# Five of the first pair's eight score tiles get their row maxima in the last four chunks of the first feed-forward part, by halves in the down product's bank, and the chunk loop is written out

## The chip, the cores and the metric

One Trainium2 chip, one of its cores. The time is the device time of one execution in microseconds (us), lower is better. Compared is the median of the runs of the changed kernel with that of the kernel before.

## What is computed

The reference, cut to what matters:

```python
x = x + 0.5 * ffn(layernorm(x), w_gate, w_up, w_down)      # (4, 1024, 128), hidden 384
x = x + attention(layernorm(x), Wq, Wk, Wv, memory, memory_norm, memory_weight)
x = x + 0.5 * ffn(layernorm(x), w_gate, w_up, w_down)
# attention: 16 query heads and 8 key heads of width 8, so 4 * 8 = 32 pairs of
# (batch, key head) with two query heads each
scores = einsum('bsnd,btnd->bnst', q4, k4) * scale
a_dot = einsum('bnst,btnd->bsnd', softmax(scores), v4)
a_mem = (elu(q) @ memory) / (elu(q) @ memory_norm)
out = a_dot * (1 - w) + a_mem * w
```

The softmax needs, for each of the 1024 query rows of a pair and each of the two query heads, the maximum over 1024 keys before the exponentials can be taken.

## The kernel before

The program is written by hand, one instruction list for each engine, ordered among each other by semaphores alone. Each engine takes its list strictly in order, so a wait holds up everything behind it on that engine.

**First part (`phase1`).** 4096 rows go through in eight chunks of 512 (c = 0 to 7). One pass of `phase1` for chunk c works on several chunks at once. On TensorE it is: gate and up products of hidden blocks 1 and 2 of chunk c (`ffn_up`, L859 and L860), transposes of chunk c+1 (`ffn_transpose`, L848), the memory product of chunk c-2 (`memory_product`, L895 and L896), block 0 of chunk c+1 (`ffn_up`), transposes of c-1 (`proj_transpose`, L877), the down product of c (`ffn_down`, L870, into the bank `y_b`), and the q, k and v products of c-1 (`proj`, L884 to L887). VectorE does `ffn_hidden` (gated L655, hid L658) for each block, `memory_read` (L706 to L713), `ffn_moments` of c+2 (L619, L623), the residual that reads `y_b` (`ffn_residual`, L668), `proj_residues` (L690 to L694), `proj_moments`, `proj_elu` (L700). ScalarE does tanh (L540), copies `x_t` (L533) and `xn_t` (L544), normalises (L514) and evicts q, k and v. In ScalarE's list the copy `x_t` of c+1 stands between tanh of block 1 and tanh of block 2. `chunk_loop` runs chunks 2 to 5 (and the pair before the first) as a hardware loop `Fori`, the rest written out.

q and k of a chunk are spilled to HBM by `spill` (SyncE's list, L279 and L282) and come back as operands of one pair by `load_pair` (six transfers, L269 and L273). The operands of pair 0 need chunks 0 and 1 alone; `load_pair(0, 0)` is issued in SyncE's pass for chunk 6.

**Row maxima.** `max_scores` (L919) puts the scores of 128 queries of one head against 1024 keys into a tensor `wide` of two banks, by two matmuls of 512 columns; `row_maxima` (L738) reduces the 1024 columns to one negated maximum in `m_neg` and then releases `wide` (semaphore `a_used`). There are two `wide` tensors, one for each head, and they are the same banks that `ffn_up` writes, so the maxima of a pair begin only after the last hidden block. A pair has 8 tiles (st) of 128 queries by 2 heads: 16 wide maxima. `first_scores` and `first_maxima` do those of pair 0, and then tiles 0 to 3 (`LEAD`) of pair 1, between the remains of the first part. When all of pair 0 are there, GpSimd splits them into bf16 parts (`split_max`), VectorE transposes them (`turn_max`, L752), a transfer (`m_to_operand`) puts them into the operand of q, and the first score product of the attention (`scores`, L954) may start. In TensorE's list it stands behind the scores of tile 3 of pair 1.

**Attention and second feed-forward part** follow; the order there is not changed.

Of the kernel before, what the change touches and what calls it, by code (L numbers as in the profile page):

```python
# [21 lines left out]
P = 128  # L22
# [8 lines left out]
TILES = S // P  # L31
# [8 lines left out]
LEAD = 4  # L40
LN_EPS = 1e-5
# [13 lines left out]
def build(nc, x, wq, wk, wv, memory, memory_norm, memory_weight, wg_t, wu_t, wd_t, out):  # L55
# [10 lines left out]
    with ctx:  # L66
# [50 lines left out]
        m_neg = sb("m_neg", [P, 2, GROUP, TILES])  # L117
        m_hi, m_mid = sb("m_hi", [P, GROUP, TILES], bf16), sb("m_mid", [P, GROUP, TILES], bf16)
# [41 lines left out]
        loaded = [sem(f"loaded{s}") for s in range(SLOTS)]  # L160
        a_ready, a_used, m_split, m_turned, m_in = (
# [32 lines left out]
        def chunk_loop(eng, body):  # L194


            for pair in (-1, 0):
                body(pair, 0)
                body(pair, 1)
            with eng.Fori(1, CHUNKS // 2 - 1) as pair:  # L200
                body(pair, 0)
                body(pair, 1)
            body(CHUNKS // 2 - 1, 0)
            body(CHUNKS // 2 - 1, 1)
# [27 lines left out]
        def quarter(q):  # L232

            return GROUP - 1 - q // 2, q % 2

# [14 lines left out]
        def _(sp):  # L250
# [106 lines left out]
        def _(pool):  # L357
# [63 lines left out]
            phase1(CHUNKS // 2, 1)  # L421

            def split_max(K, par):

                wait_alone(pool, a_used, at(2 * TILES, K, 2 * TILES))
# [32 lines left out]

            wait_alone(pool, v_sb, CHUNKS)
            values(0, 0)  # L460
            split_max(0, 0)
# [153 lines left out]
        def _(dve):  # L615
# [118 lines left out]
            def row_maxima(K, par, st, heads=range(GROUP)):  # L734

                for g in heads:
                    dve.wait_ge(a_ready, at(2 * TILES, K, 2 * st + g + 1))
# [25 lines left out]
            def phase1(pair, h):  # L763
# [3 lines left out]
                do(lambda *c: ffn_hidden(f1, *c, 1), pair, h, 0)  # L767
                do(lambda *c: ffn_hidden(f1, *c, 2), pair, h, 0)
                do(memory_read, pair, h, -2)
                if isinstance(pair, int) and 2 * pair + h == CHUNKS - 1:  # L770
                    first_maxima(0, 2)
                if not (isinstance(pair, int) and pair < 0):
                    do(lambda *c: ffn_moments(f1, *c), pair, h, 2)
                do(lambda *c: ffn_hidden(f1, *c, 0), pair, h, 1)
                do(lambda *c: ffn_residual(f1, *c), pair, h, 0)
                do(proj_residues, pair, h, -1)
                do(proj_moments, pair, h, 0)
# [9 lines left out]
            first_maxima(2, 4)  # L787
            memory_read(*before)
            first_maxima(4, 6)
            proj_residues(*last)  # L790
            first_maxima(6, 8)
            proj_elu(*last)
            first_maxima(8, 10)
            memory_read(*last)
            first_maxima(10, 2 * TILES)
            for st in range(LEAD):
                row_maxima(1, 1, st)
                if st == 0:
                    turn_max(0)
# [40 lines left out]
        def _(pe):  # L840
# [68 lines left out]
            def max_scores(it, u, J, n, st, q):  # L909
# [5 lines left out]
                if half == 0 and not (isinstance(K, int) and K == 0 and st == 0):  # L915

                    pe.wait_ge(a_used, at(2 * TILES, K, 2 * st + g - 1))
# [3 lines left out]
                if half == 1:  # L921
                    i.then_inc(a_ready, 1)

# [5 lines left out]
            def phase1(pair, h):  # L929
                do(lambda *c: ffn_up(f1, *c, 1), pair, h, 0)  # L930
                do(lambda *c: ffn_up(f1, *c, 2), pair, h, 0)
                do(lambda *c: ffn_transpose(f1, *c), pair, h, 1)
                if isinstance(pair, int) and pair == 0 and h == 1:
                    pe.wait_ge(mem_loaded, 16 * 7)
                do(memory_product, pair, h, -2)
                do(lambda *c: ffn_up(f1, *c, 0), pair, h, 1)
# [104 lines left out]
```

## Time and profile before

| | us |
|---|---|
| median of 3 runs | 918.17 (912.25 to 925.78) |
| the profiled execution | 916.06, span 914.2 |
| TensorE busy in the span | 864.4 (95%) |
| VectorE busy | 788.4 (86%) |
| ScalarE busy | 652.3 (71%) |
| mean granted TensorE clock | 0.975 of 2.4 GHz |

The span is the time from the first to the last instruction. Chunks 0 to 7 take up to about 112 us, what lies between the last down product and the first score product of the attention (called the tail here) up to 154 us, the attention up to about 850 us. The busy share of an engine is an average over these stages and says little about any one of them; what counts for the change are the first 154 us.

### The profile page before, as it was taken

The page shows a single profiled execution, that of the slowest core. Times are in us where ns is not written, and L with a number is a line of the kernel's source. Part 1 is how long each engine was busy: PE and PEld are TensorE (multiplying, and loading weights), DVE is VectorE, ACT ScalarE, POOL GpSimd, SP SyncE. Part 2 cuts the span into 40 slices and gives each one's busy share as a digit, 9 for nine tenths or more (in the row PEclk, how much of TensorE's full clock was granted, in tenths as well). Part 3 has the DMA queues.
Part 4 walks back from the last instruction along what each step waited for, and adds up shares of the span by engine and source line. Part 5 has one row for each costly group of instructions (what it writes and reads, how often), then busy time and mean ns, then how long its engine had stood idle before and what let it go on. Part 6 is the DMA issues. An engine that isn't in the chain of part 4 may idle for free.

```text
span 914.2 us, 21120 instructions
## 1 busy us (share of the span) xinstructions
PE 864.4 (95%) x7068; PEld 375.2 (41%) x7068; DVE 788.4 (86%) x1092; ACT 652.3 (71%) x1251; POOL 153.9 (17%) x529
## 2 busy tenths in 40 slices
PE   6999988999999989999999999999999999999997
PEld 4666654333333323333333333333333333333655
DVE  3777789999999979999999999999999999941765
ACT  3555521788888858888888878888888888887442
POOL 6243311011111101111111111111111111111220
PEclk9999985999999989999999999999999999999999
DMA  3224320000000000000000100000000000000011
GB/s 102 75 65 133 95 96 24 20 29 28 27 25 27 26 27 25 26 26 25 25 24 25 32 30 31 28 25 24 24 24 24 26 25 27 3 2 1 24 35 35
DMA packets 25185, 31.84 MB, mean 35 GB/s; under 512 B 2864, under 2 KB 17968, under 8 KB 25136
## 3 DMA queue, kind: packets, MB, share of 16 engines
q1 hardware_dynamic: 24448, 30.58, 10.7%
q10 hardware_dynamic: 688, 0.59, 0.3%
q8 instruction: 33, 0.54, 0.3%
q14 instruction: 16, 0.13, 0.1%
HBM read 21.73 MB, written 8.39 MB: 33 GB/s over the span
## 4 chain that ended last, share of the span: by engine, by line
PE 85%; DVE 9%; issue 4%; ACT 1%; DMA 0%; POOL 0%; DVEq 0%; ACTq 0%
PE bank L954 33%; PE bank L967 29%; DVE m_neg L738 5%; PE wide L859 5%; PE bank L870 5%; PE wide L860 4%; PE wide L919 4%; DVE o_s L761 2%; PE bank L884 1%; PE bank L895 1%; PE bank L885 1%; PE bank L887 1%; PE bank L848 1%; PE bank L877 1%; DMA x_n<-x 0%
## 5 line engine op out<-in xcount | busy, mean ns | idle before, releaser
L592 ACT ACTIVATE probs<-bank 128x512 f32<-128x512 f32 x1024 | 556.1, 595 | 151.8 <-PE bank L954 96.6
L738 DVE TENSOR_REDUCE m_neg<-wide 128x1 f32<-128x1024 f32 x512 | 606.5, 1208 | 30.7 <-PE wide L919 29.8
L954 PE MATMUL bank<-q_op,k_op 64*128 64x512 f32 x1024 | 389.0, 453 | 4.3 <-issue 4.3
L919 PE MATMUL wide<-k_op,q_op 60*128 60x512 f32 x1024 | 384.3, 459 | 5.0 <-DVE m_neg L738 4.8
L967 PE MATMUL bank<-probs,v 128*32 128x256 f32 x4096 | 329.2, 393 | 25.0 <-DVE o_s L761 25.0
L954 PEld LDWEIGHTS bank<-q_op,k_op 64*128 64x128 f32 x1024 | 157.2, 187 | 222.9 <-ACT probs L592 200.1
L967 PEld LDWEIGHTS bank<-probs,v 128*32 128x32 f32 x4096 | 81.8, 108 | 210.3 <-ACT probs L592 156.3
L919 PEld LDWEIGHTS wide<-k_op,q_op 60*128 60x128 f32 x1024 | 156.1, 190 | 21.9 <-DVE m_neg L738 19.2
L655 DVE SCALAR_TENSOR_TENSOR gated<-th,wide 128x512 f32<-128x512 f32 x48 | 32.6, 679 | 48.1 <-ACT th L540 47.8
L440 POOL COPY v<-v_all 128x72 f32 (+1 forms) x32 | 8.0, 251 | 316.5 <-PE bank L967 316.5
L540 ACT ACTIVATE th<-wide 128x512 f32<-128x512 f32 x48 | 28.5, 595 | 45.8 <-PE wide L860 45.7
L859 PE MATMUL wide<-x_t,w_f 128*128 128x512 f32 x96 | 51.9, 623 | 2.6 <-ACT x_t L533 2.2
L860 PE MATMUL wide<-x_t,w_f 128*128 128x512 f32 x96 | 49.9, 602 | 0.0
L870 PEld LDWEIGHTS bank<-w_f,hid 128*128 128x128 f32 x384 | 44.8, 192 | 5.5 <-issue 5.5
L870 PE MATMUL bank<-w_f,hid 128*128 128x128 f32 x384 | 45.6, 276 | 0.5 <-DVE hid L658 0.5
L448 POOL TENSOR_TENSOR r_mix<-r_sum,omw 128x16 f32<-128x16 f32 x32 | 7.1, 221 | 189.7 <-DVE r_sum L781 189.7
L514 ACT ACTIVATE x_hat<-x_n,rstd 128x128 f32<-128x128 f32 x64 | 27.0, 487 | 11.7 <-POOL rstd L395 11.7
L658 DVE TENSOR_TENSOR hid<-gated,wide 128x512 f32<-128x512 f32 x48 | 33.0, 687 | 1.6
L761 DVE STREAM_TRANSPOSE o_s<-bank 128x512 f32<-128x512 f32 x32 | 22.6, 706 | 11.6 <-PE bank L967 11.6
L752 DVE STREAM_TRANSPOSE m_rows<-m_parts 32x64 f32<-32x64 f32 x128 | 29.5, 231 | 2.8 <-POOL m_parts L436 1.4
L860 PEld LDWEIGHTS wide<-x_t,w_f 128*128 128x128 f32 x96 | 18.5, 193 | 23.5 <-issue 23.5
L550 ACT ACTIVATE q_p<-bank 128x512 fp32r<-128x512 f32 x8 | 4.8, 597 | 24.1 <-PE bank L884 24.1
(84 smaller groups left out, 407.8 us busy)
## 6 DMA issues: line engine op xcount, KB each, us to landing
q_op<-q_spill SPq DMA_DIRECT2D x64, 128.0 KB
k_op<-k_spill SPq DMA_DIRECT2D x128, 64.0 KB
q_spill<-q_p SPq DMA_DIRECT2D x8, 512.0 KB, 3.6
x_n<-x SPq DMA_DIRECT2D x8, 256.0 KB, 2.9
x_r<-x SPq DMA_DIRECT2D x8, 256.0 KB, 3.3
k_spill<-k_p SPq DMA_DIRECT2D x8, 256.0 KB, 4.2
out<-out_c SPq DMA_DIRECT2D x8, 256.0 KB, 2.3
q_op<-m_rows SPq DMA_DIRECT2D x64, 16.0 KB
```

The costliest lines, as they stand in the source:

```text
L592: act.activation(probs[:, i % 2, g, 4 * half:4 * half + 4, :].rearrange("p t s -> p (t s)"), t_b[(4 * i + q) % 3][:, :], ACT.Exp, scale=SM ...
L655: dve.scalar_tensor_tensor(gated[:, n % 2, :], th[:, n % 2, :], 1.0, gate_b[n % 2][:, :], ALU.add, ALU.mult).then_inc(f.gated, 1)
L658: dve.tensor_tensor(hid[:, h, k, :], gated[:, n % 2, :], up_b[n % 2][:, :], ALU.mult).then_inc(f.hidden, 1)
L738: dve.tensor_reduce(m_neg[:, par, g, st:st + 1], wide[g][:, :], AX.X, ALU.max, negate=True).then_inc(a_used, 1)
L752: i = dve.transpose(m_rows[:, :, SQ * b:SQ * b + SQ], m_parts[SQ * b:SQ * b + SQ, :, :, :].rearrange("p g a t -> p g (a t)"))
L761: dve.transpose(o_s[:, par, :, :, :].rearrange("p g t e -> p (g t e)"), pv_b[:, :]).then_inc(o_sb, 1)
L859: mm(gate_b[n % 2][:, :], w_f[:, 0, P * k:P * k + P], x_t[:, h, :], start=True, stop=True)
L860: mm(up_b[n % 2][:, :], w_f[:, 1, P * k:P * k + P], x_t[:, h, :], start=True, stop=True).then_inc(f.gu, 1)
L870: i = mm(y_b[:, P * m:P * m + P], hid[:, h, k, P * m:P * m + P], w_f[:, 2, P * k:P * k + P], start=(m == 0 and k == 0), stop=(m == TPC - 1 ...
L919: i = mm(wide[g][:, 512 * half:512 * half + 512], q_op[rows, slot, P * st:P * st + P], k_op[rows, slot, 512 * half:512 * half + 512], star ...
L954: mm(t_b[idx % 3][:, :], k_op[rows, u, P * i:P * i + P], q_op[rows, u, 512 * half:512 * half + 512], start=True, stop=True).then_inc(t_rea ...
L967: m = mm(pv_b[VPAD * b:VPAD * b + VPAD, CH // 2 * g:CH // 2 * g + CH // 2], v9[:, par, i, :], probs[:, i % 2, g, :, SQ * b:SQ * b + SQ], s ...
```

## The change

In the passes of chunks 4 to 7 TensorE and VectorE get five more steps each: `early_scores` computes the scores of 128 queries of one head against 512 keys into the bank `y_b`, and `early_maxima` reduces the 512 columns to a half maximum in the new tile `m_half`. 4 x 5 = 20 halves are tiles 0 to 4 of both heads of pair 0. There is one bank for them, so each `early_scores` waits for the maximum before it (`early_used`), the first of a chunk for the residual of the chunk before (`f1.res`), and `ffn_down` of the same chunk for the fifth maximum. After the last one `join_halves` reduces the pairs of halves to `m_neg`. The wide maxima of pair 0 that are left are 6 instead of 16. `load_pair(0, 0)` stands in SyncE's pass for chunk 4 instead of 6. `chunk_loop` is written out on the engines that use it. In the last pass `proj_moments` stands ahead of `proj_residues`, and in the tail the steps are put closer; GpSimd's `split_max(0, 0)` stands ahead of the memory addition of chunk 7.

```diff
+EARLY_FROM = 4
+EARLY_SLOTS = 5
+EARLY_TILES = (CHUNKS - EARLY_FROM) * EARLY_SLOTS // (2 * GROUP)
+EARLY_WIDES = GROUP * EARLY_TILES
...
-            for pair in (-1, 0):
+            for pair in range(-1, CHUNKS // 2):
                 body(pair, 0)
                 body(pair, 1)
-            with eng.Fori(1, CHUNKS // 2 - 1) as pair:
-                body(pair, 0)
-                body(pair, 1)
...
             for c in range(CHUNKS - 4, CHUNKS):
-                if c == CHUNKS - 2:
+                if c == EARLY_FROM:
                     sp.wait_ge(op_set, 2)
...
+            def early_maxima(pair, h, k):
+
+                for n in early_tiles(pair, h, k):
+                    st, g, half = early_tile(n)
+                    dve.wait_ge(early_ready, n + 1)
+                    dve.tensor_reduce(m_half[:, g, st, half:half + 1], y_b[:, :], AX.X, ALU.max
+                                      ).then_inc(early_used, 1)
+
+            def join_halves():
+
+                dve.wait_ge(early_used, 2 * GROUP * EARLY_TILES)
+                dve.tensor_reduce(m_neg[:, 0, :, 0:EARLY_TILES], m_half[:, :, :, :], AX.X, ALU.max, negate=True
+                                  ).then_inc(halves_done, 1)
...
+            def early_scores(pair, h, k):
+
+                for n in early_tiles(pair, h, k):
+                    st, g, half = early_tile(n)
+                    if n == 0:
+                        pe.wait_ge(loaded[0], LOADS * 16)
+                    if k == 0:
+                        pe.wait_ge(f1.res, at(2, pair, h))
+                    else:
+                        pe.wait_ge(early_used, n)
+                    rows = slice(HALF * g, HALF * g + MAXROW)
+                    mm(y_b[:, :], q_op[rows, 0, P * st:P * st + P], k_op[rows, 0, 512 * half:512 * half + 512],
+                       start=True, stop=True).then_inc(early_ready, 1)
...
+                for n in early_tiles(pair, h, EARLY_SLOTS - 1) if f is f1 else []:
+                    pe.wait_ge(early_used, n + 1)
```

TensorE's list in one pass of chunks 4 or 5 before, from block 2 of chunk c to the down product (wide is a pair of banks, bank4 to bank7 the single ones, bank5 is `y_b`):

```order
L859 MATMUL wide1<-x_t,w_f 128x512 [waits ffn1_hidden]
L860 MATMUL wide1<-x_t,w_f 128x512
...
L848 MATMUL bank4<-ident,x_hat 128x128 [waits v_sb]
...
L895 MATMUL bank6<-mem_s,q_elu 128x128 [waits k2_done,q2_done,q_elud]
...
L859 MATMUL wide0<-x_t,w_f 128x512 [waits ffn1_hidden]
L860 MATMUL wide0<-x_t,w_f 128x512
```

The same stretch and the rest up to the down product in the changed kernel (its lines: L896 and L897 are `ffn_up`, L885 the transposes of x_hat, L934 the memory product, L916 the transposes of xn_hat, L974 `early_scores`, L909 `ffn_down`):

```order
L974 MATMUL bank5<-k_op,q_op 128x512 [waits ffn1_res]
L896 MATMUL wide1<-x_t,w_f 128x512 [waits ffn1_hidden]
L897 MATMUL wide1<-x_t,w_f 128x512
L974 MATMUL bank5<-k_op,q_op 128x512 [waits early_used]
L885 MATMUL bank4<-ident,x_hat 128x128 [waits v_sb,ffn1_xhat]
...
L934 MATMUL bank6<-mem_s,q_elu 128x128 [waits k2_done,q2_done,q_elud]
...
L974 MATMUL bank5<-k_op,q_op 128x512 [waits early_used]
L896 MATMUL wide0<-x_t,w_f 128x512 [waits ffn1_hidden,ffn1_xt]
L897 MATMUL wide0<-x_t,w_f 128x512
L974 MATMUL bank5<-k_op,q_op 128x512 [waits early_used]
L916 MATMUL bank4<-ident,xn_hat 128x128 [waits xn_ready]
L916 MATMUL bank4<-ident,xn_hat 128x128 x3
L974 MATMUL bank5<-k_op,q_op 128x512 [waits early_used]
L909 MATMUL bank5<-w_f,hid 128x128 [waits ffn1_hidden,early_used,ffn1_res]
```

Between any two pieces of TensorE's work there is now a product that waits for VectorE. VectorE's list of the same pass in the changed kernel (L672 and L675 are `ffn_hidden`, L763 `early_maxima`, L723 to L730 `memory_read`, L636 and L640 `ffn_moments`, L685 the residual):

```order
L672 SCALAR_TENSOR_TENSOR gated<-th,wide0 128x512 [waits ffn1_th]
L675 TENSOR_TENSOR hid<-gated,wide0 128x512 [waits ffn1_gated]
L763 TENSOR_REDUCE m_half<-bank5 128x1 [waits early_ready]
L672 SCALAR_TENSOR_TENSOR gated<-th,wide1 128x512 [waits ffn1_th]
...
L763 TENSOR_REDUCE m_half<-bank5 128x1 [waits early_ready]
L723 RECIPROCAL r_den<-bank7 128x8 [waits am_ps]
...
L763 TENSOR_REDUCE m_half<-bank5 128x1 [waits early_ready]
L636 BN_STATS st6<-x_n 128x6 [waits xn_in1,ffn1_xhat]
...
L763 TENSOR_REDUCE m_half<-bank5 128x1 [waits early_ready]
...
L763 TENSOR_REDUCE m_half<-bank5 128x1 [waits early_ready]
L685 SCALAR_TENSOR_TENSOR x1_c<-bank5,x_r 128x512 [waits xm_done,xr_in1,ffn1_y]
```

Each of the five reductions stands behind a step that has its own wait: the first and second behind a tanh, the third behind the memory product, the fourth behind the moments, the fifth behind block 0 of the next chunk.

## Rows read from the trace of the kernel before

**Rows 1.** The page's chain that ended last, by engine.

```profile
PE 85%; DVE 9%; issue 4%; ACT 1%; DMA 0%; POOL 0%; DVEq 0%; ACTq 0%
```

**Rows 2.** Windows: length, busy PE, PEld, DVE, ACT, POOL (xcount), granted clock, DMA, GB/s.

```profile
78.36:91.81 13.45, 13.45 (x75) 8.92 (x74) 10.51 (x31) 7.97 (x20) 4.92 (x12) 1.00 0.42 128
112.40:154.30 41.90, 35.21 (x130) 20.17 (x129) 36.32 (x50) 6.80 (x20) 8.46 (x26) 0.69 0.19 62
```

**Rows 3.** Timeline of TensorE in chunk 5: start, us, operation.

```profile
78.36 1.08 PE L859 MATMUL wide<-x_t,w_f 128*128 128x512 f32 x2
...
81.84 0.60 PE L848 MATMUL bank<-ident,x_hat 128*128 128x128 f32 x4
...
83.99 1.10 PE L859 MATMUL wide<-x_t,w_f 128*128 128x512 f32 x2
...
86.22 2.84 PE L870 MATMUL bank<-w_f,hid 128*128 128x128 f32 x24
...
91.80 1.08 PE L859 MATMUL wide<-x_t,w_f 128*128 128x512 f32 x2
```

**Rows 4.** Timeline of VectorE in chunk 5.

```profile
81.79 0.69 DVE L655 SCALAR_TENSOR_TENSOR gated<-th,wide 128x512 f32<-128x512 f32 x1 [0.83 <-ACT th L540]
82.51 0.69 DVE L658 TENSOR_TENSOR hid<-gated,wide 128x512 f32<-128x512 f32 x1
...
84.32 0.69 DVE L658 TENSOR_TENSOR hid<-gated,wide 128x512 f32<-128x512 f32 x1
84.93 0.20 DVE L706 RECIPROCAL r_den<-bank 128x8 f32<-128x8 f32 x1
...
86.04 0.86 DVE L619 BATCH_NORM_STATS2 st<-x_n 128x6 f32<-128x128 f32 x4
...
87.34 0.66 DVE L655 SCALAR_TENSOR_TENSOR gated<-th,wide 128x512 f32<-128x512 f32 x1
```

**Rows 5.** Timeline of ScalarE in chunk 5.

```profile
81.18 0.58 ACT L540 ACTIVATE th<-wide 128x512 f32<-128x512 f32 x1
82.48 0.60 ACT L533 ACTIVATE x_t<-bank 128x512 f32<-128x512 f32 x1 [0.72 <-PE bank L848]
82.98 0.59 ACT L540 ACTIVATE th<-wide 128x512 f32<-128x512 f32 x1
```

**Rows 6.** Groups by line in the tail: the wide maxima, busy, mean, idle before.

```profile
L738 DVE TENSOR_REDUCE m_neg<-wide 128x1 f32<-128x1024 f32 x23 | 27.1, 1216 | 3.0 <-PE wide L919 3.0
```

**Rows 7.** Timeline of TensorE in chunk 7 and the tail.

```profile
111.71 0.73 PE L919 MATMUL wide<-k_op,q_op 60*128 60x512 f32 x4
112.38 2.95 PE L870 MATMUL bank<-w_f,hid 128*128 128x128 f32 x24
...
125.78 2.08 PE L884 MATMUL bank<-xn_t,wq_s 128*128 128x512 f32 x2
...
154.32 0.62 PE L954 MATMUL bank<-q_op,k_op 64*128 64x512 f32 x1
```

**Rows 8.** Windows: granted clock (third number from the end).

```profile
110.00:120.00 10.00, 8.34 (x55) 5.66 (x53) 8.10 (x20) 3.94 (x11) 2.21 (x6) 1.00 0.29 101
120.00:130.00 10.00, 9.20 (x36) 5.66 (x36) 7.72 (x11) 3.43 (x7) 3.32 (x8) 0.66 0.24 77
...
135.00:160.00 25.00, 21.95 (x60) 10.95 (x59) 22.94 (x25) 3.39 (x6) 3.17 (x12) 0.50 0.07 22
```

**Rows 9.** SyncE's issues, a spill's landing, and a window after a pair's load.

```profile
55.99 0.62 SPq L282 DMA_DIRECT2D k_spill<-k_p  x1
...
k_spill<-k_p SPq DMA_DIRECT2D x6, 256.0 KB, 3.7
...
325.17 0.71 SPq L269 DMA_DIRECT2D q_op<-q_spill  x1
...
334.00:335.00 1.00, 1.00 (x8) 0.50 (x4) 1.00 (x2) 0.06 (x1) 0.25 (x1) 0.50 0.01 4
```

**Rows 10.** Timeline of TensorE at the attention loop's first jump back.

```profile
329.86 0.79 PE L954 MATMUL bank<-q_op,k_op 64*128 64x512 f32 x1 [4.33 <-issue]
```

More of the change, by code:

```diff
@@ L117, in build @@
         m_neg = sb("m_neg", [P, 2, GROUP, TILES])
+        m_half = sb("m_half", [P, GROUP, EARLY_TILES, 2])
         m_hi, m_mid = sb("m_hi", [P, GROUP, TILES], bf16), sb("m_mid", [P, GROUP, TILES], bf16)
@@ L234, in quarter, with early_tiles, early_tile, wides @@
             return GROUP - 1 - q // 2, q % 2
+        def early_tiles(pair, h, k):
+            if not isinstance(pair, int) or not EARLY_FROM <= 2 * pair + h < CHUNKS:
+                return []
+            return [EARLY_SLOTS * (2 * pair + h - EARLY_FROM) + k]
+        def early_tile(n):
+            return n // (2 * GROUP), n // 2 % GROUP, n % 2
+        def wides(K, n):
+            return at(2 * TILES, K, n - EARLY_WIDES)
         def without_maxima(last, u, i):
@@ L457, in add_attention @@
                 i.then_inc(xm_added, 1)
+            split_max(0, 0)
+            phase1(CHUNKS // 2, 1)
             wait_alone(pool, v_sb, CHUNKS)
             values(0, 0)
-            split_max(0, 0)
             def pairs(it, first, last):
@@ L767, in phase1 @@
                 do(lambda *c: ffn_hidden(f1, *c, 1), pair, h, 0)
+                early_maxima(pair, h, 0)
                 do(lambda *c: ffn_hidden(f1, *c, 2), pair, h, 0)
+                early_maxima(pair, h, 1)
                 do(memory_read, pair, h, -2)
-                if isinstance(pair, int) and 2 * pair + h == CHUNKS - 1:
-                    first_maxima(0, 2)
-                if not (isinstance(pair, int) and pair < 0):
+                early_maxima(pair, h, 2)
+                if pair >= 0:
                     do(lambda *c: ffn_moments(f1, *c), pair, h, 2)
+                early_maxima(pair, h, 3)
                 do(lambda *c: ffn_hidden(f1, *c, 0), pair, h, 1)
+                early_maxima(pair, h, 4)
+                if 2 * pair + h == CHUNKS - 1:
+                    join_halves()
+                    first_maxima(EARLY_WIDES, EARLY_WIDES + 2)
                 do(lambda *c: ffn_residual(f1, *c), pair, h, 0)
+                if 2 * pair + h == CHUNKS - 1:
+                    proj_moments(pair, h)
                 do(proj_residues, pair, h, -1)
-                do(proj_moments, pair, h, 0)
+                if 2 * pair + h < CHUNKS - 1:
+                    do(proj_moments, pair, h, 0)
             def reciprocals(J, par):
@@ L786, in _ @@
             proj_elu(*before)
-            first_maxima(2, 4)
+            first_maxima(EARLY_WIDES + 2, EARLY_WIDES + 4)
             memory_read(*before)
-            first_maxima(4, 6)
+            first_maxima(EARLY_WIDES + 4, 2 * TILES)
             proj_residues(*last)
-            first_maxima(6, 8)
             proj_elu(*last)
-            first_maxima(8, 10)
+            row_maxima(1, 1, 0)
+            turn_max(0)
             memory_read(*last)
-            first_maxima(10, 2 * TILES)
-            for st in range(LEAD):
+            for st in range(1, LEAD):
                 row_maxima(1, 1, st)
-                if st == 0:
-                    turn_max(0)
             def pairs(it, first, last):
@@ L914, in max_scores @@
                 g, half = other_quarter(q)
-                if half == 0 and not (isinstance(K, int) and K == 0 and st == 0):
-                    pe.wait_ge(a_used, at(2 * TILES, K, 2 * st + g - 1))
+                if half == 0 and not (isinstance(K, int) and K == 0 and st == EARLY_TILES):
+                    pe.wait_ge(a_used, wides(K, 2 * st + g - 1))
                 rows = slice(HALF * g, HALF * g + MAXROW)
```

32 lines of the change are left out of this document (18 added, 14 removed).

## The prediction

> **What bounds the kernel now.** I read the chain that ended last first: it is TensorE for 85% and VectorE for 9% [rows 1]. A share over the span says nothing about the two stages that the change touches, so I cut the span into windows. In a pass of the first part TensorE is busy for the whole 13.45 us, VectorE for 10.51 [rows 2]: TensorE sets the pace, 78.36 to 91.80 [rows 3], and VectorE has 2.9 us to spare in several gaps. In the tail VectorE is busy for 36.32 of 41.90 us and TensorE waits between its pieces [rows 2]: there the wide maxima set the pace. So the change takes work out of a stage bound by VectorE and puts it into one bound by TensorE where VectorE has some room. Whether that pays depends on the waits, not on the busy times, so I then read the timelines of the three engines in one pass side by side [rows 3, 4, 5], all counted from the start of the pass, 78.36.
>
> **What is saved.** The tail loses 10 of its wide maxima. The 23 in the window were busy for 27.1 us and waited 3.0 for their scores [rows 6], 1.31 each, so 13.1. `join_halves` is one small reduction and a wait for its own engine; no row shows it, between nothing and the 1.22 of a wide maximum [rows 6]; I take 0.5. The score pieces that go with the maxima lie beside them. Saved: 12.6. The closer order of the tail and the moved `proj_moments` cost nothing that I count: VectorE does the same work there and stays the pace-maker.
>
> **Prices of the new steps.** A maximum over 512 columns (M) has no row. Half of the wide one is 0.61, the whole 1.22 [rows 6]; operations of VectorE on 512 columns of a bank last 0.69 and, where one follows another, start 0.61 later [rows 4], as 84.93 less 84.32. I take 0.62. An early score (E) is one matmul: four take 0.67 in a row, 111.71 to 112.38 [rows 7], 0.17 each, but those run two at a time; one alone falls between that and the 0.73 of the group. I take 0.25, and 0.05 for a release to reach the waiting engine. By busy time alone a pass would then be 13.45 + 5 x 0.25 = 14.7 on TensorE and 10.51 + 5 x 0.62 = 13.6 on VectorE. It is the order that costs more.
>
> **One pass, step by step.** There is one bank, so E and M alternate, and each M stands in VectorE's list behind something else.
> First, tanh of block 1 starts at 2.82 [rows 5], since ScalarE is still normalising; hid starts at 4.15 [rows 4], M0 at 4.76, done 5.38. TensorE is through with block 2 at 3.48 [rows 3] and now holds E1 until 5.43. The transposes behind it start at 5.68 instead of 3.48: 2.20 late.
> Second, ScalarE's copy x_t waits for these transposes, and tanh of block 2 stands behind the copy [rows 5]. So hid of block 2 moves by 2.20 too, starts at 8.16, and M1 lies at 8.77 to 9.39. Transposes and memory product (2.15 together, 81.84 to 83.99 [rows 3]) are over at 7.8; TensorE idles 1.6 for E2, and block 0 of the next chunk starts at 9.69 instead of 5.63: 4.06 late.
> Third, VectorE reads the memory product (1.11, 84.93 to 86.04 [rows 4]), does M2 until 11.12, the moments (1.30, 86.04 to 87.34) until 12.42, M3 until 13.04, gated and hid of block 0 (1.33) until 14.37, M4 until 14.99. TensorE has nothing left but the four transposes and E3, E4. The down product, which before ran beside hid of block 0, starts at 15.04 instead of 7.86 [rows 3]. That is 7.18 late, and everything behind it (residual, q, k and v, the normalising that delays the next tanh) moves by the same amount.
> A pass of chunks 4 and 5 is thus 20.6 us instead of 13.45. Chunk 6 has no moments to take, 0.5 less: 6.7. Chunk 7 has no normalising ahead of its first tanh (1.0 earlier), no transposes of x_hat and no block 0. With the same prices: M0 from 3.8 to 4.4, memory product (1.7) until 6.4, its reading (1.1) until 7.6, then M2, E3, M3, E4 in turn until 9.7, and the wide scores (0.67) with M4 beside them; the down product starts at 10.8 at the latest, instead of 7.1 after the start of the pass at 105.25 [rows 7]: 3.7. Sum over the four: 7.2 + 7.2 + 6.7 + 3.7 = 24.8.
>
> **The earlier load.** `load_pair(0, 0)` waits in SyncE's list for the spill of chunk 1. That was issued at 55.99 and lands 3.7 later [rows 9], 60.0 with the issue itself. A pair's load in the attention is issued from 325.17 on and its traffic has ended by 334.3 [rows 9]: 9.1 us. So the operands are there at 69.1, while E0 of chunk 4 would go at 66.7: TensorE waits about 2.4. Part is hidden, because E1 has to wait for M0 anyway; 1.0 remains on the chain. The loads of x queued behind it are not due for a pass.
>
> **The loop written out.** TensorE shows no gap at the loop's edges (busy 13.45 of 13.45 [rows 2]), so nothing is gained. The opposite can happen: at one jump the sequencer stood for 4.33 [rows 10]. A straight list has no such jump; I take nothing, and 4 as the bound.
>
> **The clock.** Sum so far: 24.8 + 1.0 - 12.6 = 13.2 at the full 2.4 GHz. But TensorE now idles in the middle of each pass: from 3.5 to 15.0 it has some 5.5 us of work in 11.5. Before, a stretch with 8.34 of 10 us busy was followed by one with a granted clock of 0.66, and the whole end of the tail ran at 0.50, which is 1.2 GHz [rows 8]; two 128x512 matmuls took 2.08 there against 1.08 [rows 3, 7]. I expect the clock to fall inside the passes. What it costs: block 0 of the next chunk (1.80) takes twice as long, of which VectorE's own chain hides 0.45: 1.35 a pass in three passes, 4.0. The tail already had the low clock before. Bounds: nothing, and the down product at the low clock too, 2.7 more in each of four passes, 10.7.
> The Trainium skill, "TensorE: Matmul & The Clock Gate", section "A second HAM failure mode: psum-queue depth-cycling", says that short idle gaps between groups of matmuls, as one cycles through PSUM, make the clock go back and forth between its two levels. By that rule the third rival below would be the outcome; that the fall in [rows 8] came after gaps and not after one long stop agrees with it.
>
> **Sum.** 13.2 + 4.0 = 17.2 on the profiled 916.06 (914.2 of it span) gives 933.3. The median of the three runs is 918.17, 2.1 above that execution; I leave the sum on the profiled one.
>
> **Rivals.**
> Not slower: the maxima fit into VectorE's gaps and TensorE hardly waits. For it speaks that VectorE has 2.9 spare against 3.1 of new work; against it that the gaps are not where the M stand, and that E1 needs hid of block 1, which comes 1.3 after TensorE is done with block 2. Then 20 E cost 5.0 and 12.6 is saved: 908.5. It decides at 12.6 / 4 = 3.1 more for each pass: below that the change pays, and my passes grow by 6.2 on average.
> The full clock holds through the passes: the chain alone, 916.06 + 13.2 = 929.3.
> The clock is low in most of each pass: 4.0 + 10.7 on top of the chain, 944.0. The same price comes out if M costs 1.2 instead of 0.62, five in each of four passes, 11.6 more at most.
> The writing out costs one more stop of the sequencer: 937.
>
> **How the numbers follow.** Main case (930.5 to 938) 0.35; full clock (925 to 930.5) 0.28; low clock or dear maxima (above 938) 0.22; not slower 0.12; a stop of the sequencer 0.03. The prediction is the main case's, 933.3. The range for eight in ten leaves out the pass without waits and what lies above the full price of a low clock: 922 to 945. About 2%, which is what a measurement of this kernel can tell from no change, is 18.3 us, 934.4 on this execution. Slower by more: the low clock's 0.22, a third of the main case and the stop, 0.37. Faster by more than 2% would need more than all of the 12.6 that is to be saved: 0.02. Within 2%: 0.61.
>
> **What would show it.** In the profile of the changed kernel: passes of chunks 4 and 5 near 20.6 us, at or above 21.9 if the clock falls; the transposes of x_hat 5.7 after the start of a pass and the down product 15 after it; TensorE's largest waits there for `m_half`; M of 0.6 to 0.7; a wait of some 2 us for the operands in chunk 4; from the last down product to the first score product of the attention some 29 us instead of 41.9. The prediction is wrong if passes grow by less than 3.1 us, or if M costs much more than an ordinary operation on 512 columns.

## The result, and the profile after

The changed kernel takes 968.3 us (median of 4 runs, 966.29 to 971.11) against 917.62 us for the kernel before: a ratio of 1.059, 95% interval 1.054 to 1.064. Slower was the right side, but forecast were 17 us and the change costs 51. 968.3 lies far above the range of 922 to 945.

The profiled execution has a span of 965.3, 51.1 more than before. The first score product of the attention starts at 184.97 instead of 154.32 [rows 7]. So 30.7 of the 51.1 arise in the part that was changed, and 20.4 behind it, in the attention, in which no instruction was changed.

The page of the changed kernel: the instruction queue with packets and MB, the chain by engine, and the score products of the attention (busy, mean of one in ns, idle before and its cause).

```profile
q8 instruction: 70, 1.15, 0.5%
...
PE 78%; DVE 11%; issue 5%; ACT 2%; DMA 2%; SPq 1%; POOL 0%; DVEq 0%; ACTq 0%
...
L1012 PE MATMUL bank<-q_op,k_op 64*128 64x512 f32 x1024 | 392.6, 457 | 17.3 <-issue 17.3
```

TensorE has 7 points less of the chain than in [rows 1]; VectorE, the transfers and "issue" have them.

Windows of the changed kernel, columns as in [rows 2]: the pass of chunk 5 (92.33 to 116.53), the tail, the attention and all behind it.

```profile
92.33:116.53 24.20, 19.89 (x79) 11.67 (x79) 13.61 (x36) 8.08 (x20) 4.94 (x12) 0.86 0.14 42
152.50:184.97 32.47, 27.83 (x110) 18.49 (x109) 24.88 (x41) 6.72 (x19) 6.47 (x20) 0.66 0.22 71
184.97:965.30 780.33, 734.57 (x6417) 289.86 (x6415) 674.97 (x822) 586.07 (x1088) 101.92 (x408) 0.97 0.08 24
```

The pass lasts 24.20 instead of 13.45, and TensorE idles for 4.3 of it at a mean clock of 0.86. VectorE's busy time grew by the five maxima and no more (13.61 less 10.51 is 3.1): it has 10.6 to spare and still holds TensorE up, because of where the maxima stand.

Timeline of TensorE in that pass (to be held against [rows 3]):

```profile
92.33 1.08 PE L896 MATMUL wide<-x_t,w_f 128*128 128x512 f32 x2
...
97.71 0.49 PE L974 MATMUL bank<-k_op,q_op 60*128 60x512 f32 x1 [1.11 <-DVE m_half L763]
98.14 0.66 PE L885 MATMUL bank<-ident,x_hat 128*128 128x128 f32 x4
...
102.01 0.50 PE L974 MATMUL bank<-k_op,q_op 60*128 60x512 f32 x1 [1.53 <-DVE m_half L763]
102.44 1.94 PE L896 MATMUL wide<-x_t,w_f 128*128 128x512 f32 x2
...
107.29 0.50 PE L974 MATMUL bank<-k_op,q_op 60*128 60x512 f32 x1 [0.20 <-DVE m_half L763]
```

and of VectorE (against [rows 4]):

```profile
96.37 0.69 DVE L675 TENSOR_TENSOR hid<-gated,wide 128x512 f32<-128x512 f32 x1
96.98 0.68 DVE L763 TENSOR_REDUCE m_half<-bank 128x1 f32<-128x512 f32 x1
99.94 0.69 DVE L672 SCALAR_TENSOR_TENSOR gated<-th,wide 128x512 f32<-128x512 f32 x1 [2.29 <-ACT th L557]
100.67 0.69 DVE L675 TENSOR_TENSOR hid<-gated,wide 128x512 f32<-128x512 f32 x1
101.27 0.68 DVE L763 TENSOR_REDUCE m_half<-bank 128x1 f32<-128x512 f32 x1
...
108.47 0.68 DVE L763 TENSOR_REDUCE m_half<-bank 128x1 f32<-128x512 f32 x1
```

This is the chain as foretold: a maximum behind the hid of its block, the early score behind that maximum (96.98 to 97.71), transposes behind the score (98.14), x_t and tanh behind the transposes, and VectorE idle for 2.29 until tanh comes. The two engines wait for each other in turn. The half clock shows in 1.94 for two matmuls of 512 columns at 102.44, where those at 92.33 took 1.08.

The load in chunk 4, the down products of chunks 6 and 7 (the second begins the tail), and the attention's jumps back:

```profile
71.17 0.50 PE L974 MATMUL bank<-k_op,q_op 60*128 60x512 f32 x1 [3.88 <-DMA k_op<-k_spill]
...
133.45 4.48 PE L909 MATMUL bank<-w_f,hid 128*128 128x128 f32 x24 [1.47 <-issue]
...
152.50 5.17 PE L909 MATMUL bank<-w_f,hid 128*128 128x128 f32 x24
...
361.07 0.79 PE L1012 MATMUL bank<-q_op,k_op 64*128 64x512 f32 x1 [4.32 <-issue]
450.24 0.49 PE L1012 MATMUL bank<-q_op,k_op 64*128 64x512 f32 x1 [3.05 <-issue]
...
720.15 0.57 PE L1012 MATMUL bank<-q_op,k_op 64*128 64x512 f32 x1 [3.09 <-issue]
```

The jump back of the attention loop comes every 90 us. Before, the sequencer stood at the first one alone [rows 10]; now it stands at all five, 17.3 in all. Behind such a stop the clock is down too, as two windows of the changed kernel around 450 show (granted clock third from the end):

```profile
450.00:455.00 5.00, 4.76 (x28) 1.62 (x28) 2.74 (x3) 2.34 (x5) 0.26 (x1) 0.66 0.24 79
455.00:460.00 5.00, 4.56 (x48) 1.81 (x48) 4.55 (x6) 4.05 (x8) 0.22 (x1) 1.00 0.03 9
```

The wide maxima left in the tail (against [rows 6]), and VectorE's residual behind the last down product, in the changed kernel and in the kernel before:

```profile
L755 DVE TENSOR_REDUCE m_neg<-wide 128x1 f32<-128x1024 f32 x13 | 15.3, 1218 | 0.4 <-PE wide L958 0.4
...
157.70 0.69 DVE L685 SCALAR_TENSOR_TENSOR x_c<-bank,x_r 128x512 f32<-128x512 f32 x1 [2.84 <-PE bank L909]
```

```profile
115.36 0.69 DVE L668 SCALAR_TENSOR_TENSOR x_c<-bank,x_r 128x512 f32<-128x512 f32 x1 [0.52 <-PE bank L870]
```

### The profile page after: what moved, and what is told of

It is laid out like the page before. It is cut to its first block, busy times and chain, and to the rows that moved or that the text cites. A ratio compares the mean times of both kernels' runs of the same rounds, so it can differ in the third digit from the quotient of the medians.

```text
span 965.3 us, 20914 instructions
## 1 busy us (share of the span) xinstructions
PE 890.5 (92%) x7068; PEld 386.7 (40%) x7068; DVE 789.3 (82%) x1103; ACT 652.6 (68%) x1251; POOL 154.0 (16%) x529
## 4 chain that ended last, share of the span: by engine, by line
PE 78%; DVE 11%; issue 5%; ACT 2%; DMA 2%; SPq 1%; POOL 0%; DVEq 0%; ACTq 0%
PE bank L1012 30%; PE bank L1025 27%; DVE m_neg L755 6%; PE bank L909 5%; PE wide L896 4%; PE wide L897 4%; PE wide L958 3%; DVE o_s L792 2%; PE bank L974 1%; PE bank L924 1%; PE bank L926 1%; PE bank L923 1%; PE bank L885 1%; DVE m_half L763 1%; PE bank L934 1%
## 5 line engine op out<-in xcount | busy, mean ns | idle before, releaser
L755 DVE TENSOR_REDUCE m_neg<-wide 128x1 f32<-128x1024 f32 x502 | 594.6, 1208 | 48.6 <-PE wide L958 47.8
L1012 PE MATMUL bank<-q_op,k_op 64*128 64x512 f32 x1024 | 392.6, 457 | 17.3 <-issue 17.3
L958 PE MATMUL wide<-k_op,q_op 60*128 60x512 f32 x1004 | 378.7, 460 | 1.7 <-DVE m_neg L755 1.5
L1025 PE MATMUL bank<-probs,v 128*32 128x256 f32 x4096 | 333.5, 398 | 23.3 <-DVE o_s L792 22.4
L958 PEld LDWEIGHTS wide<-k_op,q_op 60*128 60x128 f32 x1004 | 153.8, 191 | 12.0 <-DVE m_neg L755 11.7
L672 DVE SCALAR_TENSOR_TENSOR gated<-th,wide 128x512 f32<-128x512 f32 x48 | 32.6, 680 | 57.1 <-ACT th L557 56.8
L896 PE MATMUL wide<-x_t,w_f 128*128 128x512 f32 x96 | 55.7, 664 | 2.4 <-ACT x_t L550 2.2
L909 PE MATMUL bank<-w_f,hid 128*128 128x128 f32 x384 | 52.9, 302 | 4.9 <-issue 4.4
L909 PEld LDWEIGHTS bank<-w_f,hid 128*128 128x128 f32 x384 | 51.8, 217 | 11.1 <-issue 11.1
L897 PE MATMUL wide<-x_t,w_f 128*128 128x512 f32 x96 | 52.4, 629 | 0.0
L531 ACT ACTIVATE x_hat<-x_n,rstd 128x128 f32<-128x128 f32 x64 | 27.0, 490 | 11.4 <-POOL rstd L410 11.4
L675 DVE TENSOR_TENSOR hid<-gated,wide 128x512 f32<-128x512 f32 x48 | 33.0, 687 | 1.7
L897 PEld LDWEIGHTS wide<-x_t,w_f 128*128 128x128 f32 x96 | 19.6, 204 | 25.7 <-issue 25.7
```

The costliest lines, as they stand in the source:

```text
L672: dve.scalar_tensor_tensor(gated[:, n % 2, :], th[:, n % 2, :], 1.0, gate_b[n % 2][:, :], ALU.add, ALU.mult).then_inc(f.gated, 1)
L675: dve.tensor_tensor(hid[:, h, k, :], gated[:, n % 2, :], up_b[n % 2][:, :], ALU.mult).then_inc(f.hidden, 1)
L896: mm(gate_b[n % 2][:, :], w_f[:, 0, P * k:P * k + P], x_t[:, h, :], start=True, stop=True)
L897: mm(up_b[n % 2][:, :], w_f[:, 1, P * k:P * k + P], x_t[:, h, :], start=True, stop=True).then_inc(f.gu, 1)
L909: i = mm(y_b[:, P * m:P * m + P], hid[:, h, k, P * m:P * m + P], w_f[:, 2, P * k:P * k + P], start=(m == 0 and k == 0), stop=(m == TPC - 1 ...
L958: i = mm(wide[g][:, 512 * half:512 * half + 512], q_op[rows, slot, P * st:P * st + P], k_op[rows, slot, 512 * half:512 * half + 512], star ...
```

## The experiments

Two questions were open: why the attention, untouched, became slower, and what a pass of 24.2 is made of. For the first there is a count from the built programs. TensorE's list has 6336 instructions (6613 in the changed kernel). The body of the attention loop has 1738. In the kernel before it begins at number 2608, that is 48 behind a multiple of 256, and its end is still in the seventh block of 256. In the changed kernel the written out chunk loop pushes it to 2885, 69 behind a multiple of 256, and it reaches into an eighth block. (The places named below are those of the built programs. Some expectations are one off: they say 16 or 27 where it is 17 or 28.)

The instruction queue supports that this counts. In the profiles without a stop it moved 24 to 26 packets of 16 KB, which is the whole list once; with one stop 33 or 34, with five 69 or 70. So each stop goes with 9 packets, as many as the loop has blocks and one or two more, as if the loop were fetched anew. The Trainium skill, "Runtime: NRT & Kernel Launch", section "Instruction fetch mechanics", says that TensorE holds 2048 instructions, refilled in blocks of 256, and that a taken jump waits for a fetch where its target is not in the current window of two blocks. The packets of 16 KB agree with the blocks. The window of two does not agree with the traces: a loop over seven blocks jumped back five times without a stop in seven profiles. That seven blocks fit and eight do not because one of eight places is kept for the block ahead is my reading, and no run shows it directly.

**The place of the loop, nothing else.** The kernel before with four warming products more ahead of the attention:

```diff
-            stay_warm(14, pv_b)
+            stay_warm(18, pv_b)
```

> The kernel before with four more warming products at the start of TensorE's list (16 more instructions, in a stretch where TensorE idles) and nothing else. Theory A, the place of the attention loop in TensorE's list costs the time in the attention: the loop is 1738 instructions long and starts 48 past a multiple of 256 before, 69 past one in the changed kernel; here it starts 64 past. Then TensorE stops for 3 to 4 us at each of the five jumps back instead of at the first alone, and with the low clock behind each stop the kernel is about 20 us slower, ratio 1.02. Theory B, the stops come from the early scores or from the state they leave the attention in: one stop as before, ratio 1.00. The Trainium skill, Runtime: NRT & Kernel Launch, section Instruction fetch mechanics, says that TensorE holds 2048 instructions, fetched in blocks of 256; by it a loop that touches eight blocks instead of seven would be fetched anew.

Measured: 934.06 (928.59 to 936.22), ratio 1.024, interval 1.020 to 1.029. Passes still 13.45. The group of the attention's score products in its page:

```profile
L954 PE MATMUL bank<-q_op,k_op 64*128 64x512 f32 x1024 | 391.9, 457 | 20.4 <-issue 20.4
```

Five stops, from an edit that is worth about a microsecond of products.

**The written out loop alone.** The kernel before with `chunk_loop` as in the change:

```diff
-            for pair in (-1, 0):
+            for pair in range(-1, CHUNKS // 2):
                 body(pair, 0)
                 body(pair, 1)
-            with eng.Fori(1, CHUNKS // 2 - 1) as pair:
-                body(pair, 0)
-                body(pair, 1)
-            body(CHUNKS // 2 - 1, 0)
-            body(CHUNKS // 2 - 1, 1)
```

> The kernel before with the chunk loop written out on all engines that use it, nothing else of the change. The attention loop then starts at the same place of TensorE's list as in the changed kernel. Theory A: five stops at the loop's jumps, about 20 us slower (ratio 1.02), chunk passes still 13.45 us. Theory B, writing out is free and the stops come from the early scores: ratio 1.00. A third theory, straight code is itself slower to fetch in the first part: passes longer than 13.45 us.

Measured: 938.37 (935.33 to 939.5), ratio 1.030, interval 1.027 to 1.033, five stops of 18.7 in all. Passes 13.45.

**Written out, and the loop put back into seven blocks.** The same with 13 warming products fewer, which puts the loop at 17:

```diff
-            stay_warm(14, pv_b)
+            stay_warm(1, pv_b)
```

> The kernel before with the chunk loop written out and 13 warming products fewer ahead of the attention (1 instead of 14): the attention loop begins at 16 behind a multiple of 256 and ends 38 short of a block's end. Theory A (writing the loop out costs nothing by itself, only by where it puts the attention loop): no stop at a jump back, 909 to 914, ratio 0.997 to 1.004, against 1.030 for the same edit with 14 warming products. Rival (written out code is slower by itself, it has to be fetched): 925 to 940 as before.

Measured: 911.87 (910.03 to 912.6, 10 runs), ratio 1.002, interval 1.001 to 1.003. Its page:

```profile
q8 instruction: 25, 0.41, 0.2%
...
L949 PE MATMUL bank<-q_op,k_op 64*128 64x512 f32 x1024 | 387.6, 451 | 0.0
```

No stop. Writing the loop out costs nothing by itself; the 26.5 us between this run and the one before came from where it put the attention loop.

**How near to the edge.** The kernel before with 6, 9 and 15 warming products, that is 32 and 20 instructions earlier and 4 later:

> The kernel before with 8 warming products fewer ahead of the attention (6 instead of 14), nothing else; TensorE's attention loop then begins 32 instructions earlier in its list, at 16 behind a multiple of 256, and its 1738 instructions end 38 short of the end of the seventh block of 256; in the kernel before they end 6 short. Theory A (the stop at a jump back depends on how many blocks of 256 the loop touches, and a body that ends close to the block's end still stops at one or two jumps): none of the five jumps back shows a stop of over 1 us, so the kernel is 4 to 6 us faster than before (906 to 909, ratio 0.993 to 0.997), and its runs lie closer together than the 9 us of the kernel before. Rival (the one stop near 330 us belongs to the first jump back whatever the place): one stop of about 4.3 us stays at the first jump and the ratio is 1.000 within 0.003.

> The kernel before with 5 warming products fewer (9 instead of 14): the attention loop begins at 27 behind a multiple of 256 and ends 27 short of a block's end, which is the place within the block that the loop has in the retimed kernel with its five stops (944, one run 922). Theory A1 (the place within the block decides, and by some 30 instructions ahead of its end it is too late): two to five stops, 917 to 935. Theory A2 (the block boundary alone decides; the retimed kernel stopped for something else of its own, such as its higher place in the list): no stop, 909 to 913, with less spread than the kernel before.

> The kernel before with one warming product more (15 instead of 14): TensorE's attention loop begins 4 instructions later, and its 1738 instructions end 2 short of the end of the seventh block of 256 (6 short before). Theory A, edge sharp at the block: still seven blocks, one or two stops, 911 to 918. Theory A, edge soft by some instructions that are fetched ahead: up to five stops near 4 us and 930 to 936, as with 4 warming products more. Rival (the length of the warming, not the place, sets it): 0.3 us longer than before and nothing else.

| kernel | loop begins behind a multiple of 256 | its end to the end of block 7 | us, all runs | stops in the profile |
|---|---|---|---|---|
| 6 warming | 16 | 38 left | 909.7 to 912.7 (12 runs) | 0 |
| 9 warming | 28 | 26 left | 909.9 to 939.9 (9) | 0 |
| before (14) | 48 | 6 left | 908.8 to 926.8 (17) | 1 |
| 15 warming | 52 | 2 left | 917.0 to 937.3 (4) | 5 |
| 18 warming | 64 | 10 over | 928.6 to 936.2 (4) | 5 |

(The row of the kernel before gives the runs beside the kernel with 6 warming products; its stop is that of [rows 10].) With 38 left no run is long. With 26, 6 and 2 left some runs of one and the same program are, and others not: the medians are 912.68, 911.68 and 926.75, and the single times reach from that of no stop to that of five. Beyond the edge all runs are long. The stops themselves are seen in one profile of each program only; for its other runs they are read from the time. The expectation for 6 warming products missed: I took a stop for the normal case of the kernel before, but most of its runs here were as fast as this one (ratio 1.000, interval 0.999 to 1.002). What it gains is the spread. For 9 warming products both theories hold a part: four of the nine runs are long (918 to 940), and the profiled one has no stop. For 15 the times (917 to 937) lie between the two cases of the first theory, and its rival, 0.3 us, is out.

**The changed kernel, moved.** By 6 warming products fewer, and by 13:

> The changed kernel with six warming products less at the start (24 instructions), so that the attention loop starts 45 past a multiple of 256. Theory A: the jumps cost one stop as before, about 20 us less than the changed kernel, near 948 us, ratio to before 1.033; what is left is the cost of the early scores alone. Theory B: no change against the changed kernel, ratio 1.055 to 1.06.

> The changed kernel with 13 warming products fewer ahead of the attention (1 instead of 14): TensorE's attention loop begins at 17 behind a multiple of 256 and fits seven blocks of 256; the early scores and maxima are untouched. Theory A with C (of the 51 us, 20 are the stops at the jumps back and the clock behind them, 30 the waits of the early halves in passes 4 to 7): no jump back shows a stop, passes 4 to 6 still take 24.2, first score near 185, and the time is about 968 - 20 = 948, 10 to 12 above the run whose clock was held (ratio 1.037 to 1.047). Rival (the attention is slow for another reason that the early tiles bring, such as the order in which buffers come free): about 957 to 968 as with the changed kernel itself.

Measured: with 8 warming products 956.63 (949.19 to 968.02), ratio 1.055, interval 1.048 to 1.062, one stop in the profile (at the third jump back, not the first), which is of the fastest run. The loop ends 9 short of the edge, and only the fastest run is near the 948 expected: the edge again. With 1 product (loop at 17): 942.41 (940.5 to 946.39), ratio 1.035, interval 1.032 to 1.038. Windows of the latter (a pass; the attention) and of the kernel before with 6 warming products (the attention):

```profile
111.09:135.09 24.00, 19.68 (x77) 11.76 (x78) 12.46 (x27) 8.09 (x20) 3.32 (x8) 0.86 0.15 44
186.39:940.60 754.21, 723.22 (x6417) 286.58 (x6415) 674.96 (x822) 586.28 (x1088) 102.46 (x408) 0.99 0.08 24
```

```profile
154.87:908.80 753.93, 722.82 (x6417) 286.41 (x6415) 674.96 (x822) 586.01 (x1088) 101.65 (x408) 0.99 0.08 25
```

The pass is unchanged, and the attention without stops is 754 in both: 26 less than the 780.3 of the changed kernel. That splits the cost: 26 us for five stops, 5.2 each (3.5 standing, the rest at the low clock), and the remainder, 3.5% or 31 us, for the rest of the change, the early scores above all (the earlier load and the new order of the tail are in it, and no run has them by themselves). The 948 expected were too high, as they took 20 for the five stops.

**The clock in the passes.** The changed kernel, with products of the identity that nobody reads put in where TensorE waits (4 ahead of E1, 6 ahead of E2, 7 ahead of the down product, in chunks 4 to 6):

```diff
+            def hold_clock(pair, h, k):
+
+                c = 2 * pair + h
+                if EARLY_FROM <= c < CHUNKS - 1:
+                    pe.wait_ge(*{1: (v_sb, c - 1), 2: (f1.xt, c + 2), 5: (xn_sb, c)}[k])
+                    for _ in range({1: 4, 2: 6, 5: 7}[k]):
+                        mm(tr_b[:, 0:P], ident[:, :], ident[:, :], start=True, stop=True)
```

> The changed kernel with warming products (into the bank of the transposes, results unused) put where TensorE waits in the passes of chunks 4 to 6: four before the second early score, six before the third, seven before the down product. The attention loop starts 16 past a multiple of 256. Theory C, low clock costs 3.3 us a pass: the passes of chunks 5 and 6 fall from 24.2 to about 21 us, and the kernel is some 10 us faster than after_m24, near 938. Rival D, the passes are as long at any clock, since VectorE's chain sets them: passes stay at 24 and the time is that of after_m24 or above it, as the added products may be late themselves.

Measured: 934.06 (933.46 to 934.86), ratio 1.026, interval 1.023 to 1.028. Its window of chunk 6, and TensorE there:

```profile
98.00:119.00 21.00, 20.49 (x113) 13.59 (x112) 13.58 (x36) 8.08 (x20) 4.95 (x12) 1.00 0.17 51
```

```profile
108.53 2.84 PE L909 MATMUL bank<-w_f,hid 128*128 128x128 f32 x24
...
118.22 1.05 PE L969 MATMUL bank<-ident 128*128 128x128 f32 x8
119.49 0.50 PE L982 MATMUL bank<-k_op,q_op 60*128 60x512 f32 x1 [0.21 <-DVE m_half L763]
...
124.22 1.13 PE L896 MATMUL wide<-x_t,w_f 128*128 128x512 f32 x2
```

The pass is 21.04 (the next down product starts at 129.57), the clock is 1.00 throughout, and the down product takes 2.84 and block 0 of the next chunk 1.13 for its first two matmuls, as in [rows 3]. The chain through the five halves is therefore 21.04, and the low clock adds 3.2 to reach 24.2. The inserted products also pushed the loop to 17 behind a multiple of 256, and there is no stop. So this time is to be held against the 942.4 of the run with 1 warming product, not against 968: 8.3 less. Pass by pass that is 3.0 and 2.9 in chunks 5 and 6, but 0.8 in chunk 4 (28.3 against 29.1), where the wait for the load comes first and no product was put into it; another 1.0 comes from the last down product.

**Is VectorE's time on the chain?** The kernel with 1 warming product, each early maximum taken twice:

```diff
+                    dve.tensor_reduce(m_copy[:, n:n + 1], y_b[:, :], AX.X, ALU.max)
                     dve.tensor_reduce(m_half[:, g, st, half:half + 1], y_b[:, :], AX.X, ALU.max
```

> The run with 1 warming product and the early halves untouched (942), with each early maximum computed twice on VectorE, the first time into a tile that nobody reads. Theory C (TensorE and VectorE take turns over one bank, so that a maximum's whole time stands on the chain, and TensorE's clock falls in the waits): each pass of 4 to 6 grows by the 0.61 spacing of such a maximum times the four or five halves that wait, 2.4 to 3.1, more where the clock falls further: 27 to 28 instead of 24.1 a pass, and the time is 10 to 14 longer, 952 to 956. Rival (the passes are set by TensorE's extra products and their clock, and VectorE's time lies beside it, as it is busy for 12.3 of 24.2): passes unchanged, 942 to 945.

Measured: 953.17 (951.73 to 954.93), ratio 1.047, interval 1.045 to 1.049. Two passes of it:

```profile
90.52:118.09 27.57, 22.69 (x78) 14.06 (x78) 16.61 (x40) 8.07 (x20) 4.93 (x12) 0.75 0.13 39
118.09:145.88 27.79, 22.66 (x78) 14.04 (x78) 15.45 (x32) 8.08 (x20) 3.31 (x8) 0.75 0.12 38
```

A pass grew from 24.1 to 27.7, by 3.6, for 3.0 of added work on an engine that is idle for 11 us of it. The clock fell from 0.86 to 0.75; I put the other 0.6 down to it, which no run shows by itself. The time of the maxima stands on the chain.

**Other places for the halves.** Twelve halves (three tiles) instead of twenty: each score product just ahead of a TensorE step for which it has nothing to wait, one in chunk 4, three in 5 and 6, five in 7; loop as with 1 warming product. The core of the edit:

```diff
-EARLY_SLOTS = 5
-EARLY_TILES = (CHUNKS - EARLY_FROM) * EARLY_SLOTS // (2 * GROUP)
+EARLY_PLACES = {4: "c", 5: "abc", 6: "abc", 7: "abcde"}
+EARLY_TILES = sum(map(len, EARLY_PLACES.values())) // (2 * GROUP)
...
+                early_scores(pair, h, "a")
                 do(lambda *c: ffn_up(f1, *c, 1), pair, h, 0)
-                early_scores(pair, h, 0)
                 do(lambda *c: ffn_up(f1, *c, 2), pair, h, 0)
-                early_scores(pair, h, 1)
+                early_scores(pair, h, "b")
```

> The change placed anew: 12 halves (3 tiles of maxima, not 5) instead of 20; in chunks 4 to 7 each score product stands ahead of a TensorE step for which TensorE does not wait, and its maximum on VectorE right behind a step whose result is already awaited elsewhere: one in chunk 4, three each in 5 and 6, five in 7; loop as in the run with 13 warming products fewer, in seven blocks. Theory C (what cost 10.7 us a pass was that each of five halves sits in the chain of the two engines with its wait, about 1.5 us twice over): a pass of 5 or 6 costs 13.45 plus 3 x 0.25 of TensorE's own time = 14.2, two passes and the last together 3 us, the attention's head loses six wide maxima of 1.32 us = 7.9, and no stop: 904 to 908, ratio 0.990 to 0.997. Rival (any half put into a pass waits for the one before it, wherever it stands, so the place does not matter but the number does): passes 5 and 6 at 13.45 + 3/5 of 10.7 = 19.9 and the time 922 to 930.

Measured: 944.04 (921.93 to 944.78, 6 runs, five of them above 939), with five stops in the profile: the attention loop began at 28, not at 17. The passes of 15.2 are on the theory's side, but 1.0 above its number, and the time lies outside both forecasts, 904 to 908 and 922 to 930. To have the placing by itself, it was repeated with 11 waits fewer on TensorE, which other waits cover:

```diff
-                    pe.wait_ge(f1.res, at(2, pair, h))
-                    if n > 0:
+                    if k == EARLY_PLACES[2 * pair + h][0]:
+                        pe.wait_ge(f1.res, at(2, pair, h))
+                    else:
                         pe.wait_ge(early_used, n)
```

> The retimed kernel (12 halves, three in each of chunks 5 and 6, one in 4, five in 7) with 11 waits fewer on TensorE that other waits cover, so that its attention loop begins at 16 behind a multiple of 256 rather than 27. Theory A: no stop, and 18 to 22 less than the 944 of the retimed kernel: 917 to 925, ratio 1.006 to 1.014, the first score near 160, 6 later than before (passes 5 and 6 at 15.2: TensorE is busy for all of a pass of 13.45, so each half costs its own 0.43 to 0.6 there; the last pass 4.4 longer; the end 3.4 shorter). Rival (the retimed kernel's stops come from something other than the place): five stops and 944 again.

Measured, with the loop at 17: 916.52 (914.57 to 916.93), ratio 1.006, interval 1.005 to 1.008, just below the 917 to 925 expected. Windows of the pass of chunk 5 and of the tail:

```profile
89.22:104.47 15.25, 15.25 (x76) 9.55 (x76) 12.25 (x33) 7.97 (x21) 4.96 (x13) 1.00 0.23 70
...
121.98:161.66 39.68, 34.03 (x118) 21.33 (x117) 29.62 (x45) 6.74 (x19) 6.49 (x20) 0.59 0.19 58
```

In the pass TensorE is busy for all of 15.25 at the full clock: no half waits any more, and still three of them cost 1.8, since this pass had no idle TensorE time to begin with. As expected there is no stop (TensorE's score products show 0.0 idle before them). The tail gets only 2.2 shorter than the 41.9 of [rows 2], at a mean clock of 0.59 against 0.69; 1.3 of what is missing is its first piece, the down product of chunk 7, which took 4.28 instead of 2.95. Against the changed kernel it is 52 us faster, but it does not beat the kernel before: the work was moved from a stage with room on TensorE into one without.

## Why the prediction was wrong

The 34 us between the forecast 17 and the measured 51 come from these steps. The side was right because the chain of the passes was; the size was not.

**"The loop written out"** is the step that failed: +20.4 where it said "I take nothing, and 4 as the bound". It looked for gaps at the edges of the loop that was written out, found none, and asked only whether one more jump could stop. It never asked what stands behind the longer list. The stop at 329.86 [rows 10], in a loop the change does not touch, was the sign that this loop was at the edge of something: it ended 6 instructions before the end of its seventh block, and the change pushed it 21 further. The two runs of this edit alone (938.37 with the loop at 69, 911.87 with it at 17) show that the place of the loop is the cause; how the engine fetches is inferred from the packets. The rival of one more stop, 937, had the right kind of cost with a fifth of its size.

**"The clock"**: 1.35 a pass was counted, 3.2 measured in chunks 5 and 6 (24.2 less 21.04), so 3.7 over these two; in chunk 4 its part cannot be told from that of the load. Block 0 at the half clock came as forecast; the down product at the low clock stood only as a bound, and it was real in part: it took 4.48 at 133.45, where it took 2.84 before [rows 3]. The pass ends 7.3 after its down product starts (109.26 to 116.53) instead of 5.6 [rows 3], 1.7 of the 3.2.

**"What is saved"**: 9.4, not 12.6. VectorE's busy time in the tail fell by 11.4 (36.32 to 24.88), but its idle time rose by 2.0. Most of the missing 3.2 is again the clock: the tail begins with the down product of chunk 7, which now took 5.17 instead of 2.95 [rows 7], 2.2 more, and VectorE stood idle for 2.84 ahead of the residual that reads it, 0.52 before. The prediction held that the tail "already had the low clock before"; its first piece had not, and stood only in the bound of 10.7.

**"The earlier load"**: the operands came at 71.1, 2 later than worked out; TensorE waited 3.88, not 2.4, and the pass of chunk 4 was 27.0, 2.8 above the others, where 1.0 was counted. Some of it is the clock, which fell behind that wait. Why the operands came later stays open.

**"One pass, step by step"** held: 21.04 with the clock held against 20.6. The transposes came 5.81 after the start of the pass (forecast 5.68), block 0 of the next chunk after 10.11 (9.69), the down product after 16.93, forecast 15.04 and 16.39 with block 0 at the half clock. Chunk 6 was not 0.5 cheaper, and chunk 7 cost 4.7 instead of 3.7. From the start of the last down product back to that of the kernel before [rows 7], 152.50 less 112.38, the passes cost 40.1; forecast were 29.8.

**"Prices of the new steps"** held: a maximum 0.68, the next operation 0.60 to 0.61 later; an early score 0.49, of which 0.43 until the next matmul, above the 0.25 taken, but hidden in the waits.

The rival of a low clock in most of each pass (944.0) is near the 942.4 that the kernel takes without the stops, but that is partly luck. It counted 14.7 for the clock. The runs show 3.2 in each of chunks 5 and 6 and 2.2 in the last down product, at a mean clock of 0.86 in a pass; the earlier load and chunk 7 add what that rival had not in it. The Trainium skill's rule on short gaps between groups of matmuls, cited in the prediction, agrees with the passes: two matmuls of 128x512 took 1.08 at 92.33, 1.94 at 102.44 and 1.08 again at 116.53.

## What to carry to other kernels

An edit to one loop has a second effect that no row of that loop shows: it moves every later loop in the instruction list, and a loop near the size of what the engine holds can go from one stop or none to one at each jump back. Look at the packets of the instruction queue and at the idle time marked "issue" at the head of each loop, before and after, and compare an edit only with both loops in the same place. And work moved into gaps of an engine must be priced where it stands in the order: five maxima of 0.6 with 2.9 of free VectorE time in a pass still cost 7.6 of chain, plus the clock of the engine that waited.

## What the runs showed of the hardware that was not expected

A TensorE loop of 1738 instructions shows no stop in the profiles of six kernels in which it begins 16 or 17 behind a multiple of 256 (42 runs; those of each kernel lie within 6 us), and stands 3 to 4.3 us at every jump back in the three in which it reaches into an eighth block; with the low clock behind it a stop is worth 5.2. In between, with 2 to 26 instructions left in the seventh block, the times of one and the same program change from run to run by as much as several stops; why, and why the retimed kernel with 26 left was long in five of its six runs and the kernel with 9 warming products, in the same place, in four of nine, stays open. The spread of the kernel before (908.8 to 926.8 in the table) is most likely this. With 6 warming products instead of 14 it is as fast, 912.02, and no run of 12 was above 912.7.
